# Joining blocks of triangular inverses on diagonal tiles of the array, with the substitution in two row halves

**Trace summary.** The page is one execution under the profiler, slowest core; times in us unless marked ns, Lnnn a source line. Parts: engine busy times, 40 slices in busy tenths (PEclk is TensorE's granted clock), DMA queues, the critical chain, the costliest instruction groups (busy, mean ns, idle before and its releaser), DMA issues.

```text
span 151.9 us, 3290 instructions; the slowest of 8 cores (150.7 to 151.9 us)
## 1 busy us (share of the span) xinstructions
PE 138.2 (91%) x1092; PEld 121.7 (80%) x1092; DVE 123.4 (81%) x321; ACT 114.8 (76%) x342; POOL 73.6 (48%) x119
## 2 busy tenths in 40 slices
PE   7889998897999999999579999999989999998980
PEld 7779785696898888843179999999989999887970
DVE  0637998899889899999999799998389795797653
ACT  3133899999885569999899999899968755514661
POOL 7733999869986999999940650610030000000000
PEclk9999999999999999999965999999999999999999
DMA  5780842643104445451039850000044000000000
GB/s 112 247 290 12 263 154 70 211 140 94 44 4 138 145 152 167 134 170 69 0 88 321 227 201 0 4 0 0 0 142 140 0 6 0 0 0 0 4 0 35
DMA packets 3888, 14.38 MB, mean 95 GB/s; under 512 B 416, under 2 KB 928, under 8 KB 3488
## 3 DMA queue, kind: packets, MB, share of 16 engines
q1 hardware_dynamic: 3872, 14.17, 29.9%
HBM read 14.04 MB, written 0.13 MB: 93 GB/s over the span
## 4 chain that ended last, share of the span: by engine, by line
PE 52%; DVE 29%; ACT 10%; issue 4%; DMA 2%; DVEq 0%; ACTq 0%
PE work L615 12%; PE pair L615 11%; DVE pair L1124 7%; DVE prod L1120 7%; PE proj L615 6%; PE proj L793 5%; PE proj L581 4%; DVE Lneg L1250 3%; PE work L633 3%; DMA x_sb<-in_x 2%; PE work L822 2%; ACT chan_k L875 2%; PE work L688 2%; ACT Lneg L970 2%; DVE chan_k L349 2%
## 5 line engine op out<-in xcount | busy, mean ns | idle before, releaser
L581 PE MATMUL proj<-yo,w_raw 128*128 128x256 f32 (+1 forms) x192 | 37.8, 347 | 1.5 <-DVE chan_k L349 1.4
L581 PEld LDWEIGHTS proj<-yo,w_raw 128*128 128x128 f32 x192 | 31.4, 190 | 6.1 <-DVE chan_k L349 2.4
L349 DVE SCALAR_TENSOR_TENSOR chan_v<-raw_v,small,chan_v 128x255 f32<-128x255 f32 (+2 forms) x48 | 20.4, 495 | 0.1
L349 DVE SCALAR_TENSOR_TENSOR chan_k<-proj,small,chan_k 128x255 f32<-128x255 f32 (+2 forms) x48 | 19.0, 472 | 1.2 <-ACT chan_k L875 1.1
L444 POOL TENSOR_TENSOR chan_q<-chan_q,shifted 128x256 f32<-128x256 f32 x24 | 17.5, 728 | 1.9
L467 POOL TENSOR_TENSOR chan_q<-chan_q,eg 128x512 f32<-128x512 f32 x4 | 5.6, 1394 | 26.0 <-PE pair L633 12.6
L439 POOL TENSOR_TENSOR shifted<-raw_q,small 128x256 f32<-128x256 f32 x24 | 14.7, 613 | 0.0
L1124 DVE TENSOR_TENSOR pair<-prod,pair 128x31 f32<-128x31 f32 (+15 forms) x31 | 10.7, 346 | 1.1
L1120 DVE TENSOR_TENSOR prod<-lb,pair 128x31 f32<-128x31 f32 (+15 forms) x31 | 10.5, 338 | 1.1
L875 ACT ACTIVATE chan_k<-proj,small 128x256 f32<-128x256 f32 x16 | 6.6, 474 | 3.6 <-PE proj L581 3.6
L581 PE MATMUL proj<-w_raw,yo 128*128 128x512 f32 x16 | 7.6, 605 | 1.2 <-ACT zs L1020 1.1
(11 more groups left out here) (283 smaller groups left out, 391.7 us busy)
## 6 DMA issues: line engine op xcount, KB each, us to landing
w_raw<-in_w_pieces SPq DMA_DIRECT2D x16, 512.0 KB, 4.1
ffn_raw<-in_w_ffn SPq DMA_DIRECT2D x3, 1024.0 KB, 11.2
w_o<-in_w_out SPq DMA_DIRECT2D x4, 512.0 KB, 5.2
x_sb<-in_x SPq DMA_DIRECT2D x1, 256.0 KB, 3.5
small<-in_small SPq DMA_DIRECT2D x1, 144.5 KB, 3.3
out<-x_sb SPq DMA_DIRECT2D x1, 128.0 KB, 2.0
```

The costliest lines, as they stand in the source:

```text
L349: engine.scalar_tensor_tensor(out=acc, in0=src, scalar=w_conv[:, s, h, TAPS - 1 - back:TAPS - back], in1=acc, op0=ALU.mult, op1=ALU.add).t ...
L581: ins = pe.matmul(ps, a, b, start=(i == 0), stop=(i == len(terms) - 1))
```

**Starting point.**

| what | value |
|---|---|
| time, median of 3 | 153.84 us |
| profiled execution, slowest core | span 151.9 us |
| PE, DVE, ACT, POOL busy | 138.2, 123.4, 114.8, 73.6 us |
| chain that ended last | PE 52%, DVE 29%, ACT 10%, issue 4% |
| on the chain: substitution (L1120, L1124) | DVE 7% + 7% |

**Reference program.**

```python
decay = jnp.where(lower_incl, jnp.exp(gc[..., :, None] - gc[..., None, :]), 0.0)
Tm = -jnp.einsum('bhnik,bhnjk->bhnij', k_beta, k) * decay
Tm = jnp.where(strict_lower, Tm, 0.0)
eye = jnp.eye(CH, dtype=jnp.float32)
inv = solve_triangular(eye - Tm, broadcast_to(eye, Tm.shape), lower=True, unit_diagonal=True)
u = jnp.einsum('bhnij,bhnjd->bhnid', inv, v_beta)
w = jnp.einsum('bhnij,bhnjd->bhnid', inv, k_beta * jnp.exp(gc)[..., None])
...
out = core.reshape(b, s, HV * DV) @ W_out
...
hidden = silu(up) * gate      # ternary W_up, W_gate
y = einsum('bse,de->bsd', hidden, wd)
```

**Modification.** The substitution does its steps with at least 100 elements per partition (25 of 31) in two row halves: multiply of the upper rows, multiply of the lower, add upper, add lower. In level 0 both products become 32 x 32 tiles for both diagonal positions, written to the output partitions 0 to 31 and 64 to 95, and one `LM` or `MY` step handles two groups (the tile `Y0` is compact, where the old one held zeros around its blocks). In level 1 even units use partitions 0 to 63 and odd units 64 to 127 for X, Y and the outputs, and both products have 64 rows of contraction. ScalarE's evictions, the placing of X (`lift`) and the turn `YX` follow that layout; two clearings of X and Y (`pad`) go, one is added. The orders of all engines are redone; the level-1 `LM` steps now stand together.

```diff
--- before
+++ after
@@ -35,40 +35,40 @@
 
 ORDERS = {
     "tensor": """
-        ba proj.K.0 gc proj.K.1 proj.K.2 at.0 at.1 gcb.0 gcb.1 at.2 proj.K.3 at.3 gcb.2 proj.K.4 gcb.3 proj.K.5
-        proj.K.6 proj.K.7 kT.0 proj.Q.0 kU.0 gram.0.0 gram.0.1 kT.1 kU.1 proj.Q.1 gram.1.0 gram.1.1 kU.2 kT.2
-        gram.2.0 gram.2.1 kT.3 proj.Q.2 kU.3 gram.3.0 proj.Q.3 gram.3.1 proj.Q.4 eg.0 eg.1 eg.2 proj.Q.5
-        proj.Q.6 proj.Q.7 proj.V.0 proj.V.1 proj.V.2 proj.V.3 qT.0 proj.V.4 proj.V.5 proj.V.6 proj.V.7 qT.1
-        proj.Z.0 proj.Z.1 proj.Z.2 proj.Z.3 LM.0.0 LM.0.1 MY.0.0 MY.0.1 kq.0 vT.0.0 qT.2 vT.0.1 kq.1 LM.1.0
-        LM.1.1 LM.0.2 LM.0.3 MY.1.0 MY.1.1 MY.0.2 MY.0.3 kq.2 vT.1.0 LM.1.2 LM.1.3 vT.1.1 MY.1.2 vT.2.0 ye.0
-        vT.2.1 ye.1 MY.1.3 qT.3 kq.3 total st.0 st.1 kS.0 ye.2 eg.3 kS.1 vT.3.0 vT.3.1 yo.0 yo.1 o.0 o.1 ye.3
-        st.2 st.3 kS.2 kS.3 oT.0 oT.1 yo.2 yo.3 o.2 o.3 out.0 oT.2 out.1 oT.3 out.2 out.3""",
+        ba proj.K.0 gc proj.K.1 proj.K.2 at.0 at.1 at.2 gcb.0 gcb.1 at.3 proj.K.3 gcb.2 gcb.3 proj.K.4 proj.K.5
+        proj.K.6 proj.K.7 proj.Q.0 kT.0 kU.0 gram.0.0 kU.1 gram.0.1 proj.Q.1 kT.1 gram.1.0 gram.1.1 kT.2 kU.2
+        gram.2.0 gram.2.1 kT.3 proj.Q.2 kU.3 gram.3.0 gram.3.1 eg.0 proj.Q.3 proj.Q.4 proj.Q.5 proj.Q.6 eg.1
+        proj.Q.7 proj.V.0 proj.V.1 proj.V.2 proj.V.3 qT.0 proj.V.4 proj.V.5 qT.1 proj.V.6 proj.V.7 proj.Z.0 eg.2
+        proj.Z.1 proj.Z.2 LM.0.0 proj.Z.3 LM.0.1 kq.0 MY.0.0 MY.0.1 LM.1.0 kq.1 LM.1.1 qT.2 LM.1.2 vT.0.0 LM.1.3
+        vT.0.1 MY.1.0 MY.1.1 kq.2 MY.1.2 vT.1.0 vT.1.1 ye.0 vT.2.0 vT.2.1 ye.1 qT.3 MY.1.3 kq.3 st.0 st.1 kS.0
+        kS.1 ye.2 yo.0 yo.1 total eg.3 vT.3.0 vT.3.1 o.0 o.1 ye.3 st.2 st.3 kS.2 kS.3 oT.0 oT.1 yo.2 yo.3 o.2
+        o.3 out.0 oT.2 out.1 oT.3 out.2 out.3""",
...
     "vector": """
         xnT gate_ins gates gc proj.K.0 proj.K.1 proj.K.2 proj.K.3 proj.K.4 proj.K.5 proj.K.6 proj.K.7 knorm.0
         gram.0.0 gram.0.1 knorm.1 gram.1.0 gram.1.1 knorm.2 gram.2.0 gram.2.1 knorm.3 gram.3.0 gram.3.1 pack.3.1
-        pack.3.3 blocks sub.0.62 flip.1 flip.0 proj.V.0 proj.V.1 proj.V.2 YX.0.0 kq.0 kq.1 YX.0.1 proj.V.3
-        proj.V.4 proj.V.5 kq.2 YX.0.2 YX.0.3 proj.V.6 proj.V.7 ye.0 ye.1 kq.3 total kS.0 kS.1 ss.Q.0 ye.2 ss.Q.1
-        below.0 digits.0 fac.0 ye.3 fac.1 ss.Q.2 o.0 o.1 kS.2 kS.3 below.1 digits.1 fac.2 o.2 ss.Q.3 fac.3 o.3
-        below.2 digits.2""",
+        pack.3.3 blocks sub.0.31 flip.1 flip.0 proj.V.0 proj.V.1 proj.V.2 kq.0 YX.0.0 kq.1 YX.0.1 YX.0.2
+        proj.V.3 proj.V.4 proj.V.5 YX.0.3 kq.2 proj.V.6 proj.V.7 ss.Q.0 ye.0 ye.1 kq.3 kS.0 kS.1 ye.2 total
+        below.0 ss.Q.1 digits.0 fac.0 ss.Q.2 ss.Q.3 ye.3 fac.1 o.0 o.1 kS.2 kS.3 below.1 digits.1 fac.2 o.2
+        fac.3 o.3 below.2 digits.2""",
...
     "sync": """
-        small load.K.0 load.K.1 load.K.2 load.K.3 load.Q.0 wo.0 load.Q.1 load.Q.2 wo.1 load.Q.3 load.V.0
+        load.K.0 small load.K.1 load.K.2 load.K.3 wo.0 wo.1 load.Q.0 load.Q.1 load.Q.2 load.Q.3 load.V.0
         load.V.1 load.V.2 load.V.3 load.Z.0 load.Z.1 load.Z.2 load.Z.3 ffn.0 ffn.1 ffn.2 wo.2 wo.3""",
 }
 
@@ -206,9 +206,9 @@
         eg = sb("eg", [P, NG, HG, P])
         M = sb("M", [P, NG, UG, P])
         X = sb("X", [P, NG, UG, P // 2])
-        Y = [sb("Y0", [P, 2, UG, P // 2]), sb("Y1", [P, 2, UG, P // 2])]
+        Y0, Y1 = sb("Y0", [P, NG // 2, 2 * UG, BLK]), sb("Y1", [P, NG, HG, P // 2])
         lb = sb("lb", [P, BLK, BLK])
-        prod = sb("prod", [P, BLK * BLK // 4])
+        prod = sb("prod", [P, 2, BLK * BLK // 4])
         xm = sb("xm", [P, 2, BLK, BLK])
         zs = sb("zs", [P, NG, HG, DH])
         ye, yo, S = (sb(name, [P, 2, HG, DH]) for name in ("ye", "yo", "S"))
@@ -325,6 +325,16 @@
 
         def bank_of(step):
             return work[BANK[WORK.index(step)]]
+
+        def half_of(side):
+
+            return slice(side * P // 2, (side + 1) * P // 2)
+
+        def lift(b, side):
+
+            at, to = slice(BLK * b, BLK * b + BLK), P // 2 * side + BLK * b
+            x_b = X[to:to + BLK].rearrange("p g (h i) c -> p (g h) i c", i=2)
+            return x_b[:, :, side, at], xm[at, 0].rearrange("p (m i) c -> p m i c", i=2)[:, :, side, :]
 
         def raw(s, h):
 
...
                     pool.tensor_copy(chosen_rows[0:P // 2], of_four[0:P // 2].unsqueeze(2)
                                      .broadcast_to([P // 2, 2 * NG, P])).then_inc(fours_step, 1)
-                elif name == "pad":
-
-                    pool.memset(X[P // 2:], 0.0).then_inc(padded, 1)
-                    pool.memset(Y[1][P // 2:], 0.0).then_inc(padded, 1)
                 elif name == "preset":
                     pool.wait_ge(xn_ready, 1)
-                    pool.memset(Y[0][:], 0.0).then_inc(y_preset, 1)
-                    pool.memset(X[0:BLK, :, :, BLK:], 0.0).then_inc(y_preset, 1)
+                    pool.memset(X[0:BLK, :, :, BLK:], 0.0).then_inc(x_preset, 1)
+                    pool.memset(X[P // 2:P // 2 + BLK, :, :, BLK:], 0.0).then_inc(x_preset, 1)
@@ -635,38 +645,50 @@
 
             def join(step):
                 name, lv, g = step
-                x_g, m_g, y_g, l_g = X[:, g], M[:, g], Y[lv][:, g % 2], Lneg[:, g]
                 low, high = slice(0, P // 2), slice(P // 2, P)
-                if name == "LM" and lv == 0:
-
-                    pe.wait_ge(flipped, 1)
-
-                    right = g % 2
-                    at = slice(2 * BLK * right + BLK, 2 * BLK * right + 2 * BLK)
-                    col = 2 * BLK * right
-                    units = Lneg[:, g - right:g - right + 2].rearrange("p g u t -> p (g u) t")
-                    each(step, lambda i: [(units[at, i, col:col + BLK], xm[at, 1, UG * (g - right) + i, :])], BLK,
-                         2 * UG)
-                elif name == "LM":
+                if lv == 0:
+
+                    pair_units = Lneg[:, 2 * g:2 * g + 2].rearrange("p g u t -> p (g u) t")
+                    if name == "LM":
+                        pe.wait_ge(flipped, 1)
+                    else:
+                        pe.wait_ge(y_made[0], ORDINAL["LM", 0, g])
+                        pe.wait_ge(flipped, 2)
+                    ps = bank(step)
+                    for i in range(2 * UG):
+                        u = 2 * UG * g + i
+                        for right in range(2):
+                            to = slice(2 * BLK * right, 2 * BLK * right + BLK)
+                            dst = ps[to, i * BLK:(i + 1) * BLK]
+                            if name == "LM":
+                                at = slice(2 * BLK * right + BLK, 2 * BLK * (right + 1))
+                                ins = pe.matmul(dst, pair_units[at, i, to], xm[at, 1, u, :], start=True, stop=True)
+                            else:
+                                ins = pe.matmul(dst, xm[to, 0, u, :], Y0[to, g, i, :], start=True, stop=True)
+                    ins.then_inc(work_filled, 1)
+                    return
+                if name == "LM":
 
                     pe.wait_ge(m_cleared, 1)
-                    pe.wait_ge(m_made[0], g + 1)
+                    pe.wait_ge(m_made[0], ORDINAL["MY", 0, g // 2])
                     pe.wait_ge(placed[2], 1)
                     pe.wait_ge(placed[3], 1)
-                    each(step, lambda u: [(l_g[:, u, low], m_g[:, u, high])], P // 2, UG)
-                elif name == "MY" and lv == 0:
-
-                    pe.wait_ge(y_made[0], g - g % 2 + 2)
-                    pe.wait_ge(flipped, 2)
-                    each(step, lambda u: [(xm[:, 0, UG * g + u, :], y_g[:, u, :])], P // 2, UG)
-                elif name == "MY":
-
-                    pe.wait_ge(padded, 2)
-                    pe.wait_ge(y_made[1], g + 1)
+                else:
+
+                    pe.wait_ge(x_preset, 2)
+                    pe.wait_ge(y_made[1], ORDINAL["LM", 1, g])
                     pe.wait_ge(x_made[0], g + 1)
-                    pe.wait_ge(lifted[0], 1)
-                    pe.wait_ge(lifted[1], 1)
-                    each(step, lambda u: [(x_g[:, u, :], y_g[:, u, :])], P // 2, UG)
+                    pe.wait_ge(lifted[0], 2)
+                    pe.wait_ge(lifted[1], 2)
+                ps = bank(step)
+                for u in range(UG):
+                    side = half_of(u % 2)
+                    dst = ps[side, u // 2 * (P // 2):(u // 2 + 1) * (P // 2)]
+                    if name == "LM":
+                        ins = pe.matmul(dst, Lneg[high, g, u, low], M[high, g, u, high], start=True, stop=True)
+                    else:
+                        ins = pe.matmul(dst, X[side, g, u, :], Y1[side, g, u // 2, :], start=True, stop=True)
+                ins.then_inc(work_filled, 1)
 
             def idle_bank(at):
 
...
-                    act.wait_ge(y_preset, 1)
-                    col = BLK * (g % 2)
-                    dst = Y[0][2 * col:2 * col + BLK].rearrange("p a u c -> p (a u) c")[:, :, col:col + BLK]
-                    act.activation(dst, filled(step).rearrange("p a b -> p (a b)")[0:BLK]
```

(122 more changed lines are left out.)

14 lines of the change are left out of this document (2 added, 12 removed).

**Effect.** New time over old: 1.042, so slower.

The changed kernel takes 160.42 us (median of 6 runs, 159.65 to 162.53) against 153.78 us before: 1.042 times as long, interval 1.037 to 1.046.

The account below looks back on a forecast made before the run. VectorE alone bounds the substitution; then TensorE is on the chain of waits in the joins, with ScalarE evicting every product and nearly always busy. 153.84 - 1.2 (substitution) - 2.0 (joins) = 150.6 us, range 147.8 to 153.6 us.

Parts of the forecast that it names:

- the reordering: At the first joins: a new order can save the wait and the low clock, 1 us.
- Substitution: VectorE, 25 split steps from 50.6 us on: between 1 us lost and 3 us won, taken as 1.2 us won.
- the Gram operations at 0.24 us: Nearest independent VectorE operations, 128 columns on PSUM: at 0.24 us apiece a split step takes 0.95 us and gains nothing.
- the lower guess of 0.20 us: Substitution: plain multiplies or adds may issue more cheaply; at 0.20 us apiece a split step falls to 0.8 us.
- Joins: Side-by-side diagonal tiles take up to 6 us off TensorE; with ScalarE nearly always busy, 2 us together reach the end.
- ScalarE's fewer evictions: Level one of the joins: ScalarE loses two evictions and gets fewer, longer ones, some 1 us won.
- The strongest way to the other side: Halves issue at 0.26 us apiece, 25 steps cost 3 us, joins return only 2 us: 154.8 us; slower given 0.12.
- The low clock: TensorE's granted clock of 0.69 in level one's second product; reordering can save it and the wait, together 1 us.

**Why the prediction was wrong.**

The prediction said 150.6 us, from 1.2 us won in the substitution and 2.0 us in the joins with their new order. The kernel took 160.42 us.

**Main cause: the new order of the engines' work ahead of the joins.** With the lists of TensorE, ScalarE and GpSimd ahead of the joins put back, and nothing else, the kernel took 153.82 us, 6.6 us less than as changed. The prediction counted the reordering as a gain of 1 us ("can save the wait and the low clock at the first joins"). This is the step that failed. (The order in which the weights are loaded is not the cause: it stayed as changed in that kernel.) The order does its harm in two ways.

**The larger part is a stop of TensorE for want of instructions.** TensorE's instructions arrive in packets of 16 KB by DMA. Where no load is in the way, the packet in question begins when 905 to 1015 matmul and weight-load records have run, 130 to 240 ahead of its use. The new list puts the last Z projection after the first join product. That projection releases the 3 MB of feed-forward loads (the first is issued at 77.4 us on core 1), and TensorE reaches its 920th record only at 78.5 us, so that the packet stands behind the loads and comes at 82.0 to 82.3 us on four cores and at 84.6 to 87.8 us on the others. In the kernel before, the loads were ahead of it too and it came at 81.1 to 83.4 us, as the 925th to 947th record ran; but from the 920th record (81.4 us) TensorE took 7.6 us to the 1142nd (89.0 us), and did not run out. Now it takes 3.6 us (78.5 to 82.1 us on core 1), since the join products between them are made of shorter records. The `MY` products of level 0 run as 128 records in 2.2 us for all 32 units, where 32 longer ones took 3.4 us for 16 units, most of it at half the granted clock; the kernel before, core 1:

```profile
79.27 3.37 PE L615 MATMUL pair<-Y,xm 128*32 128x64 f32 x32 [1.34 <-ACT Y L1035]
```

With the old lists and the packed tiles TensorE is at the 920th record at 76.7 us, ahead of the loads (77.0 us), and stands for 0.8 us at most. So it seems to take both, fast tiles and the new order; no run had the new order with the old tiles. After its 1142nd record the changed kernel's TensorE stands still on all eight cores, 2.2 to 5.3 us from start to start, and the slowest core sets the time. With the loads held back by about 2 us and nothing else changed, no core stops and the kernel takes 156.35 us instead of 160.42 us: 4.1 us. Moving TensorE's work by 60 instructions removed this stop and brought one at the next packet, after the 1392nd record (158.8 us), and the same move made the kernel with the old lists slower, 156.23 us against 154.03 us, with a stop at that later place on all eight cores.

The Trainium skill, page "Runtime: NRT & Kernel Launch", section "Instruction fetch mechanics", says that an engine's instructions are refilled in 16 KiB blocks of 256 instructions through a DMA queue of its own, and that crossing a block boundary is mostly hidden. The packets of 16 KB agree, and so does the distance of 249 or 250 records between the two places of the stop; but here the boundary is not hidden, and the measured stop decides.

**The smaller part: TensorE and ScalarE come to the joins later.** The last Z gate, which ScalarE does just before the joins, ends at 77.9 to 79.0 us on seven cores, where it ended at 74.8 to 75.6 us; with the old lists put back it ends at 74.8 to 75.7 us. Which move in the lists does it was not isolated. What the rows show is that ScalarE waits longer for TensorE's projections: in the kernel before, the fourth Q projection stood between the last Gram products, and in the new list it and the next three come together behind them; and the last Z projection comes behind the first join product. The list of waits of the changed kernel between 46 and 82 us on its core 2 (engine, tile and line, who was waited for, us in total, times, longest), and then that of the kernel before on core 5:

```profile
ACT raw_v L909 <- PE proj L591: 4.7, 4, 1.3
...
ACT raw_q L909 <- PE proj L591: 1.8, 2, 1.1
...
ACT zs L1043 <- PE proj L591: 1.1, 1, 1.1
```

```profile
ACT raw_v L887 <- PE proj L581: 2.6, 2, 1.5
...
ACT raw_q L887 <- PE proj L581: 1.6, 1, 1.6
...
ACT zs L1020 <- PE proj L581: 0.3, 1, 0.3
```

That is 7.6 us against 4.5 us. So the 3.0 us that VectorE won ahead of the joins could not be used: on core 1 the first join product did run at 73.8 us, 2 us earlier than before, but the second only at 78.2 us, behind the last Z gate. What is left with the stop removed, 156.35 against 153.44 us, is this delay of some 3 us, less about 1 us won back in the joins (26.9 to 27.8 us from the last Z gate to the first `ye`, against 27.9 to 28.7 us); the slowest cores, 154.1 against 151.9 us, fit that.

**Substitution, forecast 1.2 us won of at most 3.** Right on VectorE; that the gain reaches the end is not shown. Two interleaved halves of a step do issue faster: a half operation takes 0.19 us and a step 0.76 us instead of 0.91 us; the Gram operations at 0.24 us were too dear a bound and the lower guess of 0.20 us fitted. 3.0 us are saved on VectorE. With the old lists, whole steps took 154.78 us and halves 154.03 us, a difference of 0.8 us. But the kernel with whole steps had stops for instructions on four of its cores (1.7 and 1.9 us on the slowest), and its other four cores ended at 150.5 to 151.9 us, no later than the cores with halves (151.0 to 152.4 us). Most of the 3 us are given back at once: VectorE's first 18 V taps take 12.66 us instead of 7.17 us, slowed beside GpSimd, so that they start 2.7 us earlier and end 2.8 us later. That alone does not settle it either: in the kernel with only the three lists put back, three cores ran these taps in 8.4 us, and they ended at 150.0 to 151.9 us, the other five at 150.7 to 152.2 us.

**Joins, forecast: TensorE saves up to 6 us and little reaches the end.** Right in both, but the 1 us counted for ScalarE's fewer evictions did not come either. The two diagonal positions do overlap: 128 records of 32-wide tiles in 2.2 us, where 64 took 2.1 us. The Trainium skill, page "TensorE: Matmul & The Clock Gate", Part 3, "Packing small matmuls", says that small matmuls in different tile positions run at the same time; these rows agree. With the old lists the whole change, tiles and halves together, ends at 153.82 to 154.03 us, level with the kernel before (153.44 to 153.70 us). Busy time from 75 to 104 us on core 0 (window, length, then TensorE's matmuls, its weight loads, VectorE, ScalarE, GpSimd), first the kernel before, then the changed one with the old lists:

```profile
75.00:104.00 29.00, 26.75 (x388) 25.47 (x388) 27.95 (x60) 27.56 (x73) 10.49 (x12) 0.88 0.38 110
```

```profile
75.00:104.00 29.00, 22.18 (x442) 19.43 (x442) 28.72 (x61) 25.43 (x72) 11.95 (x14) 0.82 0.40 110
```

TensorE is relieved of 4.6 us and ScalarE of 2.1 us, but VectorE is busy 28.72 of 29.00 us, and the stretch from the last Z gate to the first `ye` takes 29.3 us on every core, against 27.9 to 28.7 us before. The prediction had named ScalarE as what holds the joins; in these rows VectorE, with the V taps, is the fuller of the two.

**The strongest way to the other side** was said to be halves that issue too slowly. They do not; the slower time came by a way that was not in the sum at all. The rows of the kernel before showed no stop, as its slower tiles left some 7 us between the packet and the place where it was needed (an estimate: that place was not seen in that kernel).

**The low clock is not the main cause.** It was forecast to shrink and it grew, from 3.4 or 6.8 us at half the clock to mostly 17 or 20 us. But with the loads held back 13.7 to 17.1 us of it stayed and the 4.1 us were gone all the same. With the old lists two cores with 10.2 and 17.1 us of it ended 0.2 us apart, and in the changed kernel cores 1 and 3, with the same stop of 2.24 us and 6.8 and 17.1 us of low clock, ended 1.5 us apart, 0.3 us of which they had already at the last Z gate, so that 10 us more of it cost at most 1.2 us there. All variants with the packed tiles have a low stretch of 10 us or more on nearly every core, also the one without any stop. What brings it on was not isolated.

**What to carry to other kernels.**

When small packed matmuls speed TensorE up, look at where its instruction packets arrive (the row "instruction" of the DMA queues) and issue no large load between the request and the place where the last packet runs out; a stop put down to "issue" at the same count of records on every core is the sign. Look for it in every variant before two of them are compared. Before counting a gain on one engine, read in the trace whether the engines beside it can start earlier too, and what they will then run at the same time. Judge a redone order by putting back the old one alone: here the same instructions in another order were worth 6.6 us.

**What had not been expected of the hardware.**

- A stop of 2.2 to 5.3 us after the same record on all eight cores, for one 16 KB packet of instructions, while 98% of the DMA engines' time went to a 3 MB load.
- Between the 920th record, about where the packet came in the kernel before, and the stop (the 1142nd) lie some 220 records, which TensorE ran in 3.6 us with packed tiles; without them it took 7.6 us for as many.
- A VectorE tap of 255 columns took 0.47 us alone and 0.82 to 1.50 us beside GpSimd's multiplies and copies; in another kernel 18 taps in a row took 7.17 us beside one GpSimd multiply, which then took 6.46 us instead of 1.45 us.
- Eight cores with the same program ended 3.2 to 4.9 us apart with the stop (7.4 us in the profiled execution, where core 2 was late from the start), and 1.3, 1.9 and 3.9 us apart with the loads held back.
